# Softmax maxima as three bf16 parts, and the normalisation behind them on VectorE

### What does this kernel compute?

```python
x = x + linear_attention(layernorm(x))                     # layer 0
x = x + softmax_attention(layernorm(x), ctx)               # first segment
x = x + bit_ffn(layernorm(x))
x = x + softmax_attention(layernorm(x))                    # second segment
x = x + softmax_attention(layernorm(x), ctx, mask)         # third segment
x = x + routed_ffn(layernorm(x))                           # 8 experts, the largest one is used
# softmax_attention: softmax(q k^T / sqrt(8)) v Wo + b, for each head
```

### What does the change do?

The maxima's tile mx has 32 columns for each of 4 groups, of which 4 held maxima and the rest zeros. Now columns 0 to 3 hold the f32 maxima, 4 to 7 what is left when the upper half of the word (a bf16 number) is taken away, 8 to 11 what is left of that. The selector has -1 in the rows of all three, and the matmul reads upper halves of both operands as bf16. The two subtractions stand on VectorE behind the maxima, each behind a semaphore, and the transpose of the maxima waits for the second. The normalisation of tile t+6 moves from ahead of the maxima to behind the subtractions.

```diff
         for g in range(NPQ):
-            c[p % QUARTER == NPQ * b + g, C_SEL + P * b + S * g:C_SEL + P * b + S * g + S] = -1.0
+            for part in range(3):
+                c[p % QUARTER == 2 * NPQ * part + NPQ * b + g, C_SEL + P * b + S * g:C_SEL + P * b + S * g + S] = -1.0
...
+        def upper(parts):
+            return parts[:, :, :].bitcast(BF16).rearrange("p j (c two) -> p j c two", two=2)[:, :, :, 1]
+        def upper_of(rows):
+            return rows.bitcast(BF16).rearrange("p (c two) -> p c two", two=2)[:, :, 1]
...
-                    if live(t + 6):
-                        wait(dve, s["t_done"], t + 5)
-                        layernorm_scale(nc, dve, k, tile_of(t + 6, seg), ln, xn[r % 2][:, :], ready_at=t + 7
-                                        ).then_inc(ln["normed"], 1)
                     if live(t + 3):
                         dve.wait_ge(s["visit_done"], visits(t, seg, span))
                         wait(dve, s["mt_done"], t + 3)
...
                         largest(1)
+                        dve.wait_ge(s["max_done"], 2 * t + 8)
+                        nc.vector.tensor_tensor(mx[:, :, 4:8], mx[:, :, 0:4], upper(mx)[:, :, 0:4], ALU.subtract).then_inc(s["max_mid"], 1)
+                        dve.wait_ge(s["max_mid"], t + 4)
+                        nc.vector.tensor_tensor(mx[:, :, 8:12], mx[:, :, 4:8], upper(mx)[:, :, 4:8], ALU.subtract).then_inc(s["max_low"], 1)
+                    if live(t + 6):
+                        wait(dve, s["t_done"], t + 5)
+                        layernorm_scale(nc, dve, k, tile_of(t + 6, seg), ln, xn[r % 2][:, :], ready_at=t + 7
+                                        ).then_inc(ln["normed"], 1)
...
                                 last = nc.tensor.matmul(
-                                    ps_s[:, j, 256 + P * b:256 + P * b + P], k.const[rows, C_SEL + P * b:C_SEL + P * b + P],
-                                    xcts[(r + 1) % 2][rows, MT:MT + P], start=False, stop=b == 1)
+                                    ps_s[:, j, 256 + P * b:256 + P * b + P], upper_of(k.const[rows, C_SEL + P * b:C_SEL + P * b + P]),
+                                    upper_of(xcts[(r + 1) % 2][rows, MT:MT + P]), start=False, stop=b == 1)
...
                     if live(t + 3):
-                        pe.wait_ge(s["max_done"], 2 * t + 8)
+                        pe.wait_ge(s["max_low"], t + 4)
                         nc.tensor.transpose(ps_m[:, MT:MT + P], mx[:, :, :].rearrange("p j c -> p (j c)"), ident
```

More of the change, by code:

```diff
@@ L675, in softmax_attention @@
         names = ["consts", "product", "t_done", "mt_done", "xct_sb", "proj_done", "q_sb", "k_sb", "km_done", "v_sb",
-                 "visit_done", "max_done", "exp_done", "av_done", "rden", "norm_done", "y_done", "biased", "x_done"] + [
+                 "visit_done", "max_done", "max_mid", "max_low", "exp_done", "av_done", "rden", "norm_done", "y_done", "biased", "x_done"] + [
                  "rstats", "rmv", "rve", "rpow", "rprod", "rshift", "rtail", "rxn", "rt_done", "l_done", "lg_sb", "order",
```

### Where does the old version spend its time?

How to read it: one execution, slowest core, us unless ns; L and a number is a source line. 1 busy time by engine, 2 the same in 40 slices (tenths; PEclk the granted TensorE clock), 3 DMA queues, 4 the chain that set the end, 5 groups by cost and what they waited for, 6 DMA issues and landing times. The chain is left out here.

```text
span 1602.5 us, 74456 instructions
## 1 busy us (share of the span) xinstructions
PE 1453.2 (91%) x27803; PEld 1189.0 (74%) x27804; DVE 1107.4 (69%) x3445; ACT 1028.6 (64%) x2819; POOL 756.0 (47%) x2066
## 2 busy tenths in 40 slices
PE   6999599999989999999999998888898987499997
PEld 4777388888864444458888887777777776499997
DVE  5888567777768888867777776667777776344443
ACT  6998277777757877876776776666666665133332
POOL 3553144444433443434444443557777776444443
PEclk9999599999999999999999999999999999699999
DMA  7992000000000000000000000111111111377674
GB/s 200 396 398 102 9 18 21 20 19 21 21 6 1 0 0 0 0 1 4 4 4 4 4 4 21 26 28 35 38 39 36 38 38 28 122 228 229 227 229 145
DMA packets 85366, 110.87 MB, mean 69 GB/s; under 512 B 33682, under 2 KB 62501, under 8 KB 85102
## 3 DMA queue, kind: packets, MB, share of 16 engines
q1 hardware_dynamic: 80494, 98.01, 19.1%
q0 software_dynamic: 4320, 8.53, 1.5%
q10 hardware_dynamic: 288, 0.50, 0.1%
HBM read 63.34 MB, written 44.12 MB: 67 GB/s over the span
## 5 line engine op out<-in xcount | busy, mean ns | idle before, releaser
L983 ACT ACTIVATE sx_pt<-sx_ps_s 128x512 f32<-128x512 f32 x384 | 228.6, 597 | 169.3 <-DVE sx_mx L800 107.5
L944 POOL TENSOR_TENSOR sx_km<-sx_kt,const_sb 128x128 f32<-128x128 f32 x384 | 145.8, 399 | 393.7 <-ACT sx_kt L1009 285.4
L800 DVE TENSOR_REDUCE sx_mx<-sx_ps_s 128x8 f32<-128x512 f32 x384 | 247.2, 684 | 15.4 <-PE sx_ps_s L1116 10.0
L415 DVE TENSOR_SCALAR sx_xn<-x_sb,sx_ln_mv,sx_ln_r 128x128 f32<-128x128 f32 x192 | 66.7, 347 | 217.2 <-POOL sx_ln_r L967 217.1
L822 DVE RECIPROCAL sx_rden<-sx_ps_o 128x128 f32<-128x128 f32 x192 | 180.8, 942 | 6.0 <-PE sx_ps_o L1135 6.0
L1376 PE MATMUL sx_ps_s<-w1t,ffn_xdt 128*128 128x512 f32 x384 | 175.5, 592 | 0.0
L1028 ACT ACTIVATE sx_qm<-sx_ps_j,sx_qb,const_sb 128x128 f32<-128x128 f32 x384 | 153.7, 455 | 0.0
L1099 PE MATMUL sx_ps_s<-sx_km,sx_qm 32*128 32x128 f32 x3072 | 141.3, 298 | 0.1
L1024 ACT ACTIVATE sx_xct<-sx_ps_m 128x256 f32<-128x256 f32 (+3 forms) x203 | 96.0, 473 | 57.9 <-PE sx_ps_m L1188 40.3
L1130 PE MATMUL sx_ps_o<-sx_pt,sx_vz 128*32 128x64 f32 x6144 | 126.0, 223 | 0.6 <-DVE sx_ot L836 0.6
L1135 PE MATMUL sx_ps_o<-sx_pt,const_sb 128*32 128x128 f32 x3072 | 121.8, 273 | 2.8 <-issue 2.8
(11 more groups left out here) (249 smaller groups left out, 3709.0 us busy)
## 6 DMA issues: line engine op xcount, KB each, us to landing
exp_w1b<-in_L_ffn_w_dram SPq DMA_DIRECT2D x71, 512.0 KB, 3.7
x_sorted<-no_row SPq DMA_DIRECT2D x1, 34320.0 KB, 94.9
sx_cn<-in_ctx_dram SPq DMA_DIRECT2D x128, 64.0 KB, 2.0
exp_xg<-x_sorted SPq DMA_DIRECT2D x71, 66.0 KB, 2.5
sx_mi<-in_mask_BxSxS_ik_dram SPq DMA_DIRECT2D x128, 32.0 KB
out_dram<-exp_y,exp_token POOLq DMA_INDIRECT x71
x_sorted<-x_sb,place POOLq DMA_INDIRECT x64, 2.4
x_sb<-in_x_dram SPq DMA_DIRECT2D x1, 512.0 KB, 5.0
```

Source lines behind the costliest of these rows:

```text
L800: nc.vector.tensor_reduce(mx[:, 2 * hf:2 * hf + 2, 0:4], ps_s[:, 2 * hf:2 * hf + 2, 0:256].rearrange("p j (c x) -> p j c x", x=S), axis=AX ...
L944: last = nc.gpsimd.tensor_tensor(km[(r + 1) % RING][:, b, :, :], kt[:, b, :].unsqueeze(1).broadcast_to([P, NPQ, S]), kmask.unsqueeze(2).br ...
L983: nc.scalar.activation(pt[r % 2][:, 2 * hf:2 * hf + 2, :, :, :].rearrange("p j b h q -> p j (b h q)"), ps_s[:, 2 * hf:2 * hf + 2, 256:512] ...
```

### What were the times without the change?

| | us |
|---|---|
| median of 3 runs (1596.82 to 1603.76) | 1599.07 |
| profiled execution: time / span | 1604.31 / 1602.5 |
| PE busy in the span | 1453.2 (91%) |
| PEld busy | 1189.0 (74%) |
| DVE busy | 1107.4 (69%) |
| ACT busy | 1028.6 (64%) |
| POOL busy | 756.0 (47%) |

### What happened to the run time?

Change in run time: +2.2%.

The changed kernel takes 1635.07 us (median of 4 runs, 1633.33 to 1637.38) against 1600.62 us of the kernel before (4 runs): a ratio of 1.0217, 95% interval 1.019 to 1.0245: clearly slower, though the interval doesn't settle whether by more than 2%. That is 34 us more, on the side that was forecast, and more than twice the forecast 15 us.

A forecast was written before the change was run, and what follows sets the result against it. The prediction took the loop through TensorE and VectorE as the bound, not TensorE alone. Its terms, 64 x 0.1 (second segment) + 64 x 0.15 (first) and nothing in the third, gave 16 us: 1614 us, range 1584 to 1636.

The forecast's parts named there:

- the side that was forecast: Whole kernel: slower, given 0.58, against 0.2 for the same and 0.22 for faster.
- transpose of the normalised tile later: Second segment, TensorE: the normalised tile arrives some 2.25 us after the visit with the weight load, 0.53 us late.
- visit shorter: Score visit: the maxima's addition falls from 0.63 to an estimated 0.35 us a tile, 0.28 us saved.
- old wait behind that transpose gone: Second segment: the transpose of the maxima started 0.28 us late; on average about 0.14 us of that stall goes.
- 0.21 us each with their wait: VectorE behind the maxima: two dependent subtractions, as short as the 158 ns one, some 0.21 us each with their wait.
- +0.1 us a tile: Second segment: 0.53 us late against 0.28 us saved and about 0.14 us of old stall gone.
- about cancel: Third segment: the maxima's earlier start and the longer VectorE chain about cancel, so nothing is added.
- the surcharge forecast at 0.15 us a tile: First segment: the context transpose already hides the old stall, so +0.15 us a tile.
- one block of 1.28 us: VectorE's maxima, priced at 1.28 us in the sum that has the normalised tile arrive at 2.15 us.
- The rival of the prediction: Subtractions and normalisation overlap, the tile comes in time, two thirds of 54 us are kept; faster was given 0.22.
- the price named there: Whole kernel in the overlap case: near 1563 us.

### Why the prediction had the side right and the size wrong

**Main cause.** The two dependent subtractions stand in line between the end of the score visit and TensorE's transposes, and this line closes the loop. With the subtractions and the wait on them taken out of the changed kernel, and nothing else (the scores then lack the middle and low parts), it took 1558.4 us instead of 1635.1 us, 77 us less, 0.40 us for each of 192 tiles; the usual interval between two tiles fell from 4.41 to 3.99 us in the first segment and from 4.20 to 3.78 us in the second. With the normalisation ahead of the maxima they cost nearly as much: 1584.9 us without them, 1648.6 us with them, 64 us more. With the same two subtractions at the end of VectorE's iteration, where nothing waits for their result, it took 1562.9 us: the work costs about 5 us, within the spread of the runs, and its place some 72 us. VectorE's load isn't the limit: in the 200 us from 740 us on it is busy 166.90 us in the changed kernel, and 187.04 us with the subtractions at the end of the iteration, while TensorE's busy time rises from 177.46 to 196.31 us. View by windows: the changed kernel, the one without subtractions, and the one with them at the end (stretch, its length, busy us of PE, PEld, DVE, ACT, POOL, then PE's clock, share of the DMA engines, GB/s):

```profile
740.00:940.00 200.00, 177.46 (x5264) 154.32 (x5264) 166.90 (x469) 141.79 (x376) 89.28 (x235) 0.99 0.02 4
```

```profile
740.00:940.00 200.00, 194.37 (x5820) 169.38 (x5816) 166.53 (x415) 156.53 (x416) 96.71 (x260) 1.00 0.02 4
```

```profile
740.00:940.00 200.00, 196.31 (x5886) 171.01 (x5888) 187.04 (x528) 158.78 (x422) 98.94 (x265) 1.00 0.02 4
```

**What the other two parts give.** The bf16 pass alone took the kernel from 1602 to 1585 us, the moved normalisation alone to 1593 us, both together to 1558 us: 44 us, more than 17 and 9 us added. The faster visit is worth little while the maxima wait behind the normalisation and its input from GpSimd, and the earlier maxima are worth more when the visit is short. So the change is made up of +77 us for the subtractions and -44 us for the other two parts.

By segments, from the first to the last output projection of 64 tiles (us):

| | first | second | third |
|---|---|---|---|
| bf16 pass and moved normalisation, against before | 259.2 - 266.7 = -7.5 | 247.4 - 267.0 = -19.6 | 339.4 - 352.4 = -13.0 |
| the subtractions on top | 282.6 - 259.2 = +23.4 | 271.5 - 247.4 = +24.1 | 363.7 - 339.4 = +24.3 |

**The forecast's terms, beside the traces.** The prediction added up, for the second segment, how late the transpose of the normalised tile starts, what the shorter visit saves, and how much of the old wait behind that transpose goes (there the transpose of the maxima used to wait for VectorE). The same terms from the start times on TensorE, changed kernel against before, mean over a segment (us a tile; six intervals at the ends of the first and the third segment are left out):

| | forecast (second segment) | first | second | third |
|---|---|---|---|---|
| transpose of the normalised tile later | +0.53 | +0.65 | +0.53 | +0.48 |
| visit shorter | -0.28 | -0.34 | -0.34 | -0.33 |
| old wait behind that transpose gone | -0.14 | -0.04 | -0.13 | -0.05 |
| rest of the loop | | -0.01 | +0.01 | +0.10 |

**The steps that held.** The prediction priced the subtractions at 0.21 us each with their wait; the trace has them 0.21 us apart, 0.17 us long. Its three terms for the second segment hold nearly one by one; it gave +0.1 us a tile, and 4.5 us / 64 = 0.07 us was measured.

**The steps that failed.** First, and the larger miss, the third segment: the prediction let the earlier start of the maxima and the longer chain on VectorE "about cancel", with no row on that segment's waits behind it. They don't: the transpose came 0.48 us later for 0.33 us saved, and the segment cost 11.3 us where nothing was forecast. The subtractions cost 24.3 us there, about as in the other two, and what the bf16 pass and the move gave back was 13.0 us. Second, the first segment: the surcharge forecast at 0.15 us a tile was 15.9 us / 64 = 0.25 us. The prediction said itself that the context transpose hides the old wait there, so its own terms give 0.53 - 0.28 = 0.25 us; the 0.15 us doesn't follow from them. That the sum of these terms was met is partly luck: the transpose was 0.65 us late and not 0.53 us, and the visit saved 0.34 us and not 0.28 us. The sum took the maxima as one block of 1.28 us; but the second half may start only behind ScalarE's first exponentials, and when the maxima start right behind the visit, ScalarE is still copying v. There the two halves took 1.59 us, and in the second segment 1.49 us.

That the bf16 pass and the move gave back 7.5 us in the first segment and 19.6 us in the second comes from the same two things, by the start times of the kernel without subtractions: of the difference of 0.16 us a tile, 0.11 us is the old wait, which the context transpose had already hidden in the first segment, and 0.05 us the later transpose of the normalised tile. Of the 33.1 us between the two profiled executions, 1.4 us lie outside the three stretches.

**The rival of the prediction** was that subtractions and normalisation overlap and the kernel falls to about 1563 us. They hardly do: the second subtraction starts 0.04 us after the first ends, the normalisation 0.07 us before the second ends (804.01, 804.22 and 804.32 us). That the price named there is near what the kernel without subtractions on the path reaches is chance.

**What misled on the way.** After the result the moved normalisation was suspected as well; the kernel with the move alone was expected at 1615 to 1635 us and took 1592.9 us, and putting it back into the changed kernel made that slower, 1648.6 us. One of two transposes must wait for what VectorE does last, and the normalisation is the shorter wait as soon as its own input from GpSimd is no longer waited for ahead of the maxima: VectorE's wait for that input was 217.1 us in all before and 5.6 us with the move alone.

**The price of a small operation, and busy shares.** The trace gives 175 ns for a subtraction of 16 elements a partition. The Trainium skill, in "VectorE: DVE Perf Modes", section on the TRN2 errata, gives an f32 tensor_tensor of N elements as (N+151)/0.96 ns, found exact there at N of 512 and 2048. That is 174 ns for 16 elements, an estimate by that page, nearly all of it the fixed term; the trace agrees. TensorE was 91% busy before, and 64 us taken from its matmuls gave 17 us by themselves. The Trainium skill, in "Perfetto Trace Analysis", section "Identifying the Most-Contended Engine", warns that the busy share of matmuls is no good measure of how close one is to the roofline. The trace fits that, though what it shows here is a loop over several engines, and the page's reason is that matmuls are pipelined.

**What stays open.** In the third segment of the changed kernel 29 visits release ScalarE and VectorE late, by 0.16 to 0.57 us; GpSimd's scatter began between 0.48 us before and 0.07 us after the end of each of them, and only one visit with the scatter so near was on time. Without the subtractions only 2 visits were late, so up to 7 us of the 24.3 us there may be this and not the chain, an estimate from the mean start of the maxima, 0.16 us against 0.06 us after the visit. With the scatter moved to a later place no visit was late, but GpSimd's router work came late and the kernel took 1673.4 us. The scatter isn't enough by itself: in the kernel before with the normalisation alone moved, 19 visits had it as near and none was late. So the scatter's share was not separated from the chain's, and the cause of the late release isn't known.

### What carries over to other kernels?

Ask of each small instruction whether the next engine waits for it: two subtractions of 16 columns cost 77 us on the path and about 5 us beside it. When a matmul is made cheaper by preparing its operand, price the preparation by the loop that it lengthens, per segment and by that segment's own rows; a busy engine's saved time counts only as far as that engine closes the loop. Where two halves of a job wait for different engines, price them as two.

### What did the runs show of the hardware?

- Eight bf16 matmuls that read every second halfword of f32 words lead the next group by 0.22 us (802.16 to 802.38 us), 28 ns each, while sixteen f32 ones took 0.55 us (802.81 to 803.36 us before), 34 ns each. No run has the same bf16 matmuls without the stride, so whether it costs anything isn't shown.
- A 16-column subtraction on VectorE takes 175 and 177 ns on average in the changed kernel's chain (214 and 189 ns at the end of the iteration), a 128-column operation on two tensors in the same loop 265 to 292 ns: most of it doesn't depend on the size.
- In the third segment of the changed kernel, two engines released at once, up to 0.57 us behind the end of the matmuls that they waited for, when GpSimd's indirect scatter started near that end (29 of 30 visits); the reason wasn't found.
